# Local attention with the probabilities as weights: queries in the partitions, sums in a column beside the values

**Trace summary.** How to read it: one execution, slowest core, us unless ns; L and a number is a source line. 1 busy time by engine, 2 the same in 40 slices (tenths; PEclk the granted TensorE clock), 3 DMA queues, 4 the chain that set the end, 5 groups by cost and what they waited for, 6 DMA issues and landing times.

```text
span 4261.1 us, 78473 instructions
## 1 busy us (share of the span) xinstructions
PE 3577.6 (84%) x28256; PEld 1949.9 (46%) x28256; DVE 2772.8 (65%) x4579; ACT 2357.1 (55%) x2906; POOL 1500.7 (35%) x1468
## 2 busy tenths in 40 slices
PE   3778788787874799999999999947999999999998
PEld 1222222222222455555555555534555555555555
DVE  4777676776754666676667666545666766676664
ACT  1555555455552456656665666434666566656664
POOL 1101001010102355445544554323544455445543
PEclk7999999999996899999999999968999999999999
DMA  2221212212112001000000001020010001000100
GB/s 47 39 51 35 47 40 42 47 37 45 40 26 71 9 23 33 29 22 27 31 31 22 27 23 34 23 72 8 23 38 24 22 27 37 24 22 27 32 25 28
DMA packets 149350, 139.72 MB, mean 33 GB/s; under 512 B 11420, under 2 KB 147664, under 8 KB 149200
## 3 DMA queue, kind: packets, MB, share of 16 engines
q1 hardware_dynamic: 149200, 137.78, 12.7%
HBM read 70.40 MB, written 33.55 MB: 24 GB/s over the span
## 4 chain that ended last, share of the span: by engine, by line
issue 36%; POOL 24%; PE 6%; DVE 2%; POOLq 1%; ACT 1%; DVEq 0%; ACTq 0%
POOL f_u L1427 6%; POOL f_u L1432 6%; POOL f_hT_l L1443 4%; POOL f_Pl L1451 3%; POOL f_Pl L1453 2%; POOL f_xb L1459 2%; PE f_p L951 1%; PE f_p L1090 1%; POOL f_mark_l L1448 1%; PE f_p L1068 1%; POOL f_qst L1437 1%; PE f_p L1032 1%; DVE f_negm L1312 0%; PE f_p L1043 0%; PE f_p L968 0%
## 5 line engine op out<-in xcount | busy, mean ns | idle before, releaser
L646 DVE TENSOR_REDUCE m_negm<-m_p 128x2 f16<-128x1024 f32 x512 | 605.0, 1220 | 244.2 <-PE m_p L465 215.8
L565 ACT ACTIVATE m_Pr<-m_p 128x1024 f32<-128x1024 f32 x512 | 492.9, 1018 | 266.7 <-PE m_p L483 266.2
L1427 POOL TENSOR_TENSOR f_u<-f_u,f_bt 128x1024 f32<-128x1024 f32 x128 | 302.0, 2359 | 613.3 <-DVE f_bt L1284 613.3
L685 POOL TENSOR_TENSOR m_rc<-m_rc,m_rs 128x1024 f32<-128x1024 f32 x32 | 75.4, 2357 | 974.9 <-DVE m_rs L641 973.3
L492 PE MATMUL m_o<-m_Pr,m_vm 128*32 128x512 f32 x2048 | 364.0, 667 | 17.1 <-ACT m_Pr L565 16.8
L1443 POOL TENSOR_TENSOR f_hT_l<-f_hp,f_hT_h 128x512 f16<-128x512 f32 x192 | 221.6, 1154 | 411.1 <-ACT f_hp L1205 409.9
L951 PE MATMUL f_p<-f_wq_h,f_xT_h 128*128 128x512 f16 x768 | 295.9, 385 | 65.8 <-DVE f_mark_x L1270 49.0
L1197 ACT ACTIVATE f_G<-f_p,f_bias 128x512 f32<-128x512 f32 x192 | 131.4, 684 | 339.1 <-PE f_p L1090 339.1
L1312 DVE TENSOR_REDUCE f_negm<-f_p 128x4 bf16<-128x1024 f32 x256 | 295.8, 1222 | 15.7 <-PE f_p L984 15.7
L465 PE MATMUL m_p<-m_KT,m_QT 48*128 48x512 f16 x1024 | 203.0, 410 | 115.0 <-ACT m_Pr L565 40.5
L1090 PE MATMUL f_p<-f_xhT_h,f_w_h 128*128 128x512 f16 (+1 forms) x768 | 293.5, 382 | 6.9 <-DVE f_mark_h L1379 4.9
(11 more groups left out here) (227 smaller groups left out, 8388.3 us busy)
## 6 DMA issues: line engine op xcount, KB each, us to landing
f_xs<-out SPq DMA_DIRECT2D x32, 512.0 KB, 4.7
f_xr<-out SPq DMA_DIRECT2D x32, 512.0 KB, 3.8
f_xh<-attn_res SPq DMA_DIRECT2D x32, 512.0 KB, 3.9
out<-f_xb SPq DMA_DIRECT2D x32, 512.0 KB, 3.0
m_xin<-in_L_attn_x SPq DMA_DIRECT2D x16, 512.0 KB, 4.2
m_QT<-m_hi SPq DMA_DIRECT2D x128, 64.0 KB
m_KT<-m_hi SPq DMA_DIRECT2D x128, 64.0 KB
out<-m_xn SPq DMA_DIRECT2D x16, 512.0 KB, 6.5
```

The lines of the kernel that those rows point to most:

```text
L565: act.activation(Pr[kt % 2][:, 2 * u:2 * u + 2, :].rearrange("p h t -> p (h t)"), psum[w.slot("M2", g, kt, u)][:, :], ACT.Exp).then_inc(*w ...
L646: dve.tensor_reduce(negm[:, t, pr // 2, :, pr % 2], psum[w.slot("M1", h, u)][:, :].rearrange("p (a k) -> p a k", a=2), AX.X, ALU.max, nega ...
L1427: pool.tensor_tensor(u[t][:], u[t][:], bt[:], ALU.add).then_inc(*bt_used.up(I))
```

**Old kernel.**

| | us |
|---|---|
| time, median of 3 | 4266.92 |
| the profiled execution: time | 4262.84 |
| its span | 4261.1 |
| TensorE (PE) busy | 3577.6 (84%) |
| VectorE (DVE) busy | 2772.8 (65%) |
| ScalarE (ACT) busy | 2357.1 (55%) |
| GpSimd (POOL) busy | 1500.7 (35%) |

**Reference program.**

```python
def local_attention(q, k, v):                       # b, h, n, d = 16, 8, 512, 64
    bq = q.reshape(b, h, w, WINDOW, d) * QK_SCALE
    ...
    bk, bv = (look_around(bk), look_around(bv))     # this window and the one before
    sim = jnp.einsum('bhwid,bhwjd->bhwij', bq, bk)
    sim = jnp.where(mask, -jnp.finfo(sim.dtype).max, sim)
    attn = jax.nn.softmax(sim, axis=-1)
    out = jnp.einsum('bhwij,bhwjd->bhwid', attn, bv)
    return out.reshape(b, h, n, d)
# in _layer
o = local_attention(q, k, v)
o = o.transpose(0, 2, 1, 3).reshape(b, n, INNER)
x = x + o @ wo
```

**Modification.** The product of probabilities and values has the probabilities as weights (128 x 128 f32) and the values with a column of ones as 65 moving columns; the queries come out in the partitions, with their sum in column 64. VectorE takes the reciprocal and multiplies straight from PSUM into `on`; two steps `OT` a batch, each for two pairs, transpose `on`, and ScalarE and VectorE split it. `RD`, `RX`, `OL`, `od` and `X` go. All five engines' lists are changed to suit.

```diff
         "PE": """C.V,0 C.V,1 C.V,2 C.V,3 A.XT C.ST,0 A.QK,0 C.ST,1 A.QK,1 C.ST,2 A.QK,2 C.ST,3 A.QK,3 F.W1,0 F.W1,1 C.L1,0 C.L1,1
-               F.W1,2 C.L1,2 C.L1,3 F.W1,3 F.W1,4 F.W1,5 C.LM F.W2,0 C.L2,0 F.W2,1 F.W2,2 C.L2,1 C.PV,0 C.L2,2 C.RD,0 C.PV,1 C.RX,0
-               C.RD,1 C.L2,3 C.RX,1 C.PV,2 C.RD,2 C.PV,3 C.RX,2 N.XH C.RD,3 C.WO,0 C.RX,3 C.WO,1 C.WO,2 C.WO,3""",
+               F.W1,2 C.L1,2 C.L1,3 F.W1,3 F.W1,4 F.W1,5 C.LM F.W2,0 C.L2,0 F.W2,1 F.W2,2 C.L2,1 C.PV,0 C.L2,2 C.L2,3 C.PV,1 C.PV,2
+               C.OT,0 C.PV,3 N.XH C.OT,1 C.WO,0 C.WO,1 C.WO,2 C.WO,3""",
...
         "DVE": """A.XT A.QK,0 A.QK,1 A.QK,2 A.QK,3 F.W1,0 F.W1,1 C.L1,0 C.L1,1 F.W1,2 C.L1,2 C.L1,3 C.LM A.RN F.W1,3 F.W1,4 F.W1,5
-               F.W2,0 F.W2,1 N.LN F.W2,2 C.RD,0 A.SH,0 C.RX,0 C.OL,0 C.RD,1 C.RX,1 C.OL,1 C.RD,2 C.RX,2 C.OL,2 C.RD,3 N.XH C.RX,3
-               C.WO,0 C.OL,3 C.WO,1 C.WO,2 C.WO,3 A.SH,1 N.ZB A.SH,2 A.SH,3""",
+               F.W2,0 N.LN F.W2,1 F.W2,2 A.SH,0 C.PV,0 C.PV,1 C.PV,2 C.OT,0 C.PV,3 N.XH C.OT,1 C.WO,0 C.WO,1 C.WO,2 C.WO,3 A.SH,1
+               A.SH,2 N.ZB A.SH,3""",
         "POOL": """A.QK,0 A.QK,1 A.QK,2 A.QK,3 F.H1,0 F.H1,1 F.H1,2 A.NM,0 F.H1,3 F.H1,4 F.H1,5 A.SQ,0 C.L2,0 C.L2,1 A.NM,1 C.L2,2 C.L2,3
-               A.SQ,1 A.NM,2 N.LS A.SQ,2 A.NM,3 A.SQ,3""",
-        "SP": """A.XT F.W2,0 C.XR F.W2,1 N.LX F.W2,2 N.XH""",
+               N.LS A.SQ,1 A.NM,2 A.SQ,2 A.NM,3 A.SQ,3""",
+        "SP": """F.W2,0 A.XT N.LX F.W2,1 F.W2,2 C.XR N.XH""",
...
# TensorE, pv
-                for j in range(NT):
-                    n = min(2 * W, T - j * W)
-                    for i in range(2):
-                        h = 2 * hp + i
-                        pe.matmul(ps[i * DH:(i + 1) * DH, j * W:j * W + n], vl[:, j, h * DH:(h + 1) * DH],
-                                  Pl[h % 4][:, 2 * j * W:2 * j * W + n], start=(j == 0), stop=(j == NT - 1), skip_group_check=True)
...
+                for e in range(2):
+                    h = 2 * hp + e
+                    for t in range(NT):
+                        for j in range(max(t - 1, 0), t + 1):
+                            at = 2 * j + t - j
+                            mm = pe.matmul(psum[w.slot("PV", hp)][:, e * T + t * (DH + 1):e * T + (t + 1) * (DH + 1)],
+                                           Pl[h % 4][:, at * W:(at + 1) * W], vl[:, j, h, :], start=(t == 0), stop=(j == t),
                                            skip_group_check=True)
...
+            def ot(I, half):
+                w.wait(w.is_drained("PV", 2 * half + 1), w.is_free("OT", half))
+                for c in (2 * half, 2 * half + 1):
+                    for t in range(NT):
+                        mm = pe.transpose(psum[w.slot("OT", half)][:, (c % 2) * T + t * P:(c % 2) * T + (t + 1) * P],
+                                          on[:, t, c * P:(c + 1) * P], identf[:])
...
# ScalarE (pv, rd and ol go)
+            def ot(I, half):
+                act.wait_ge(*w.is_full("OT", half))
+                act.activation(oT_h[:, 2 * half:2 * half + 2, :].rearrange("p c t -> p (c t)"), psum[w.slot("OT", half)][:, :], ACT.Copy)\
+                    .then_inc(*oT_h_ready.up(I))
...
# VectorE (rd, rx and ol go)
+            def pv(I, hp):
+                dve.wait_ge(*w.is_full("PV", hp))
+                ps = psum[w.slot("PV", hp)][:, :].rearrange("p (e r) -> p e r", e=2)[:, :, 0:NT * (DH + 1)]\
+                    .rearrange("p e (t d) -> p e t d", t=NT)
+                dve.reciprocal(rden[:, hp], ps[:, :, :, DH]).then_inc(*rden_ready.up(I))
+                dve.wait_ge(*rden_ready.now(I))
+                dve.tensor_tensor(on[:, :, hp * P:(hp + 1) * P].rearrange("p t (e d) -> p e t d", e=2), ps[:, :, :, 0:DH],
+                                  rden[:, hp].unsqueeze(3).to_broadcast([P, 2, NT, DH]), ALU.mult).then_inc(*w.frees("PV", hp))
+
+            def ot(I, half):
+                dve.wait_ge(*oT_h_ready.at(I, half + 1))
+                dve.tensor_tensor(oT_l[:, 2 * half:2 * half + 2, :].rearrange("p c t -> p (c t)"), psum[w.slot("OT", half)][:, :],
+                                  oT_h[:, 2 * half:2 * half + 2, :].rearrange("p c t -> p (c t)"), ALU.subtract)\
+                    .then_inc(*w.frees("OT", half))
```

More of the change, by code:

```diff
@@ L766, in layers_phase @@
         "PE": """C.V,0 C.V,1 C.V,2 C.V,3 A.XT C.ST,0 A.QK,0 C.ST,1 A.QK,1 C.ST,2 A.QK,2 C.ST,3 A.QK,3 F.W1,0 F.W1,1 C.L1,0 C.L1,1
-               F.W1,2 C.L1,2 C.L1,3 F.W1,3 F.W1,4 F.W1,5 C.LM F.W2,0 C.L2,0 F.W2,1 F.W2,2 C.L2,1 C.PV,0 C.L2,2 C.RD,0 C.PV,1 C.RX,0
-               C.RD,1 C.L2,3 C.RX,1 C.PV,2 C.RD,2 C.PV,3 C.RX,2 N.XH C.RD,3 C.WO,0 C.RX,3 C.WO,1 C.WO,2 C.WO,3""",
+               F.W1,2 C.L1,2 C.L1,3 F.W1,3 F.W1,4 F.W1,5 C.LM F.W2,0 C.L2,0 F.W2,1 F.W2,2 C.L2,1 C.PV,0 C.L2,2 C.L2,3 C.PV,1 C.PV,2
+               C.OT,0 C.PV,3 N.XH C.OT,1 C.WO,0 C.WO,1 C.WO,2 C.WO,3""",
         "ACT": """C.V,0 C.V,1 C.V,2 C.V,3 A.XT C.ST,0 A.QK,0 C.ST,1 A.QK,1 C.ST,2 A.QK,2 C.ST,3 A.QK,3 F.W1,0 F.W1,1 F.H1,0 F.W1,2
-               F.H1,1 F.W1,3 F.H1,2 F.W1,4 F.H1,3 C.LM F.W1,5 F.H1,4 F.H1,5 A.HI,0 C.L2,0 C.L2,1 C.PV,0 C.L2,2 C.RD,0 C.PV,1 C.OL,0
-               C.RD,1 C.L2,3 C.OL,1 C.PV,2 C.RD,2 A.HI,1 C.PV,3 C.OL,2 N.XH C.RD,3 A.HI,2 C.OL,3 A.HI,3""",
+               F.H1,1 F.W1,3 F.H1,2 F.W1,4 F.H1,3 F.W1,5 C.LM F.H1,4 F.H1,5 A.HI,0 C.L2,0 C.L2,1 C.L2,2 C.L2,3 C.OT,0 A.HI,1 N.XH
+               C.OT,1 A.HI,2 A.HI,3""",
         "DVE": """A.XT A.QK,0 A.QK,1 A.QK,2 A.QK,3 F.W1,0 F.W1,1 C.L1,0 C.L1,1 F.W1,2 C.L1,2 C.L1,3 C.LM A.RN F.W1,3 F.W1,4 F.W1,5
-               F.W2,0 F.W2,1 N.LN F.W2,2 C.RD,0 A.SH,0 C.RX,0 C.OL,0 C.RD,1 C.RX,1 C.OL,1 C.RD,2 C.RX,2 C.OL,2 C.RD,3 N.XH C.RX,3
-               C.WO,0 C.OL,3 C.WO,1 C.WO,2 C.WO,3 A.SH,1 N.ZB A.SH,2 A.SH,3""",
+               F.W2,0 N.LN F.W2,1 F.W2,2 A.SH,0 C.PV,0 C.PV,1 C.PV,2 C.OT,0 C.PV,3 N.XH C.OT,1 C.WO,0 C.WO,1 C.WO,2 C.WO,3 A.SH,1
+               A.SH,2 N.ZB A.SH,3""",
         "POOL": """A.QK,0 A.QK,1 A.QK,2 A.QK,3 F.H1,0 F.H1,1 F.H1,2 A.NM,0 F.H1,3 F.H1,4 F.H1,5 A.SQ,0 C.L2,0 C.L2,1 A.NM,1 C.L2,2 C.L2,3
-               A.SQ,1 A.NM,2 N.LS A.SQ,2 A.NM,3 A.SQ,3""",
-        "SP": """A.XT F.W2,0 C.XR F.W2,1 N.LX F.W2,2 N.XH""",
+               N.LS A.SQ,1 A.NM,2 A.SQ,2 A.NM,3 A.SQ,3""",
+        "SP": """F.W2,0 A.XT N.LX F.W2,1 F.W2,2 C.XR N.XH""",
     }
@@ L806, in tiles_of @@
             "PV": lambda: [(("PV", *r), "pair", 1)],
-            "RD": lambda: [(("RD", *r), "pair", 1)],
-            "RX": lambda: [(("RX", *r), "pair", 1)],
+            "OT": lambda: [(("OT", *r), "pair", 1)],
             "WO": lambda: [(("WO",), "pair", 1 if r[0] == 0 else None)],
@@ L831, in layers_phase @@
         masks, mask0, sel = sb("masks", [P, 2, P], BF16), sb("mask0", [P, 2, P], BF16), sb("sel", [P, H, P], BF16)
-        ones = sb("ones", [P, 32], F32)
-        zeros = sb("zeros", [P, P], BF16)
         xs = sb("xs", [P, NT, D], F32)
@@ L842, in layers_phase @@
         QT, KH, KL = qkt[:, 0:H], qkt[:, H:2 * H], qkt[:, 2 * H:]
-        vl = sb("vl", [P, NT, INNER], F32)
+        vl = sb("vl", [P, NT, H, DH + 1], F32)
         negm, negm4, mT = sb("negm", [P, NT, H], BF16), sb("negm4", [P, NT, P // G32, G32], BF16), sb("mT", [P, T], BF16)
@@ L846, in layers_phase @@
         Pl = [Pall[:, r, :] for r in range(4)]
-        od = [sb(f"od{r}", [P, 2, T], F32) for r in range(2)]
-        den, rden = sb("den", [P, NT, 2], F32), [sb(f"rden{r}", [P, NT, 2], F32) for r in range(2)]
-        X = [sb(f"X{r}", [P, NT, 2, DH], F32) for r in range(2)]
+        rden, on = sb("rden", [P, NP_, 2, NT], F32), sb("on", [P, NT, INNER], F32)
         oT_h, oT_l = sb("oT_h", [P, NP_, T], F16), sb("oT_l", [P, NP_, T], F16)
@@ L873, in layers_phase @@
         bt_used, u_ready, hi_ready, ss_ready, stack_ready = S("bt_used"), S("u_ready"), S("hi_ready"), S("ss_ready"), S("stack_ready")
-        rden_ready, x_ready, oT_h_ready, oT_l_ready = S("rden_ready"), S("x_ready"), S("oT_h_ready"), S("oT_l_ready")
+        rden_ready, oT_h_ready = S("rden_ready"), S("oT_h_ready")
         negm_ready = S("negm_ready")
@@ L883, in layers_phase @@
         const_done, mask_zero, mask_done = [ctx.enter_context(nc.semaphore("f_" + n)) for n in ("const_done", "mask_zero", "mask_done")]
-        N_CONST, N_MASK = 8, 12
+        N_CONST, N_MASK = 7, 12
         out_v = out.rearrange("b (t p) d -> b p t d", p=P)
@@ L1026, in pv @@
                 pe.wait_ge(*w.is_free("PV", hp))
-                ps = psum[w.slot("PV", hp)]
-                for j in range(NT):
-                    n = min(2 * W, T - j * W)
-                    for i in range(2):
-                        h = 2 * hp + i
-                        pe.matmul(ps[i * DH:(i + 1) * DH, j * W:j * W + n], vl[:, j, h * DH:(h + 1) * DH],
-                                  Pl[h % 4][:, 2 * j * W:2 * j * W + n], start=(j == 0), stop=(j == NT - 1), skip_group_check=True)
@@ L1045, in pv @@
                                            skip_group_check=True)
                 mm.then_inc(*w.fills("PV", hp))
```

(17 more changed lines are left out.)

**Estimate beforehand.** TensorE was taken to bound the steady rounds; 2.5 us of waits plus 4 us of its work gave 6.5 us a round, 208 us over 32, less 20 given back: 4267 - 188, about 4080 us, range 4000 to 4170.

**After the run.** Run time went down by 2.5%.

The changed kernel took 4158.1 us (median of 4; 4148.0 to 4161.62) against 4264.07 us before it on the same chip (4260.47 to 4271.48): ratio 0.975, interval 0.9736 to 0.9764. It is 106 us faster. The forecast was 4080 us, with a range that held the time, and 188 us of gain.

What follows compares the result with a forecast made beforehand.

Steps and rivals of the forecast that it cites:

- TensorE bounds the rounds: In the attention layers' steady rounds TensorE, busy 684.64 of 740 us at full clock, was taken as the bound.
- The term of the waits: TensorE's idle time before the transposes of sums and X: 3.6 us a round, about 1 us remaining, 2.5 us gained.
- TensorE's own work: Product, sums and transposes on TensorE: 3.83 us a pair becomes about 2.85 us, 4 us a round gained.
- The amount given back: A tenth of the gain, 20 us, lost where VectorE or GpSimd's masks set the next product's start.
- The slower side: Unhidden f32 load, some 160 ns a record: product 4.5 us a pair, 1.9 us a round lost, about 4330 us; slower 0.05.

**Why the prediction was right in direction and range, and its gain 1.8 times too large.**

- **TensorE bounds the rounds: right.** TensorE is busy 79.69 us of a round of 85.78 us before, and 79.13 of 82.02 us after. What ScalarE and VectorE saved (6.74 and 2.71 us a round) bought nothing by itself: with TensorE freed from waiting for them, while they kept all their old work, the kernel took 4151.21 us.
- **The main cause of the measured 106 us is the waits.** In each round TensorE stood idle for 3.7 us ahead of the transposes of the sums and of the reciprocals, until ScalarE's copies were there. After the change 0.5 us of such waits is left, 3.2 us of the 3.76 us a round. It is shown by the old kernel with the same instructions on TensorE and all its reads of the chain's results replaced by constants: 82.20 us a round, 4151.21 us, against 82.02 us and 4158.1 us for the change.
- **It takes the whole chain, not one wait.** With only the transposes reading constants, the old kernel took 4210.52 us: of 3.7 us a round, 1.8 us came back ahead of `WO`, which waited for the last pair's split, and 0.5 us as a wait for the masks. (`WO` is the output projection behind the attention.) The changed kernel's chain is shorter and frees TensorE of nearly all of it: one reciprocal and one product on VectorE a pair (0.21 and 0.69 us), one step of transposes, one copy and one subtraction for two pairs, with the norm's transposes in between. How much of this is the shorter chain and how much the later place of the transposes in TensorE's list, no run separates.
- **The term of the waits was sized too small.** The prediction took 2.5 us a round, leaving 1 us of wait; 0.5 us is left, and the gain is 3.2 us. It also counted nine rounds of 80 us in 740 us; they are 8.6 of 85.8 us, so that the waits that it read as 3.6 us a round were 3.7 us.
- **The step that failed is TensorE's own work.** The prediction put the new product's records at 85 ns, between the pitches of f32 and f16 transposes (109 and 55 ns), 2.4 us a pair, and so 4 us a round gained. They run at 113 to 117 ns, 3.15 to 3.27 us a pair, longer than the 2.67 us of the old product with its sums. The fewer transposes pay for that. TensorE's busy time fell by 0.56 us a round in place of 4 us, and 0.46 us of this comes with the waits: the old instructions, freed of the waits, are busy for 79.23 us a round, the new ones for 79.13 us. The f32 transposes' 109 ns, which also load 128 f32 columns, was the row to take.
- **Why the pitch is 113 ns.** Not the moving columns: with 128 of them in place of 65 the kernel took 4151.5 us and a record 118 ns, and with 32 or 33 a record took 116 ns at full clock. What those runs held fixed is the f32 load of 128 columns, and the load row is busy without a gap in the product (below), so that the load is the likely limit. A fixed price of every f32 record isn't it: in the kernel before, the sums took 1.00 us for 16 records with weights of 32 columns, 63 ns each. That the pitch shrinks with a narrower load wasn't shown: alternating 64 and 128 columns made a record 155 ns.

```profile
2417.40:2423.60 6.20, 6.20 (x58) 6.20 (x57) 0.90 (x2) 1.84 (x3) 3.55 (x10) 1.00 0.01 3
```

The Trainium skill, "TensorE: Matmul & The Clock Gate", section "LDWEIGHTS (loading the stationary operand)", gives a load as its columns divided by 1.2 in ns, which is 107 ns for 128 columns; the trace's 113 ns a record agrees to within 6 ns. By that rule a load of 64 columns is 53 ns, and the run that alternated 64 and 128 columns, at 155 ns a record, doesn't bear this out. The f16 transposes of the kernel before load 128 columns too and went at 55 ns a record. So the traces of this case bear the rule out for full f32 loads alone.

- **The amount given back.** The prediction took off a tenth for VectorE and GpSimd. In a round of the trace there is the 0.5 us of waits named above and no wait for GpSimd's masks. Its sum also went over 32 rounds alike: 26 rounds gave 3.76 us each, 98 us, and the rest of the kernel the remaining 8 us. That the time still fell in the stated range is in part luck: the work was sized 3.4 us a round too large, and against it stood the waits, 0.7 us too small, and the tenth taken off.
- **The slower side** needed 160 ns a record, and this didn't come. But at 113 ns nothing much is left of the gain in TensorE's own work: with the waits set aside the change is worth some 3 us (26 x 0.10 us, an estimate from the two busy times), and 15 us (26 x 0.56 us) at the most.
- **The new order of the side steps isn't the cause.** Alone on the old kernel, the moved loads and the moved steps that don't belong to the product cost 27 us (4286.64 us against 4259.63 us).

**What to carry to other kernels.**

Where an engine is over 90% busy and still the bound, count the waits inside its stream first, and ask of each whether it would reappear further down the same chain: here freeing the first two waits alone gave 49 us of the 106, and freeing TensorE of the whole chain gave all. For small f32 matmuls price a record by the nearest row that loads the same weights, not by its moving columns. Swapping which operand is the weights can make the matmuls themselves slower and still pay, if the result lands in the layout in which it is normalised.

**What the runs showed of the hardware that wasn't expected.**

- TensorE's granted clock can fall while its row is busy throughout. With 32 or 33 moving columns in 24 of 28 records the clock went from 1.00 (2.4 GHz) to 0.50 (1.2 GHz) in the third of the four products of a round, with TensorE busy 2.00 of 2.00 us and its loads too, and came back only after the f16 matmuls of `WO` had begun; 6.02 us for a product in place of 3.31 us, and 4387.81 us in place of 4158.1 us. With 65 or 128 columns, and the same loads, it stayed at 1.00 in the steady rounds. With 65 columns and 12 of 28 loads only 64 wide it fell to 0.50 again, TensorE busy 3.00 of 3.00 us. The Trainium skill, "TensorE: Matmul & The Clock Gate", section "Part 1: The HAM clock gate (the "warmup" mystery)", says that the clock is set by how busy TensorE has been recently. The trace shows the two levels, but the clock fell while the profile's busy row stood at 100%, so that row isn't the measure by which it falls.
- Half-width weights in 12 of 28 f32 records, alternating with full ones, raised the mean pitch at full clock from between 113 and 117 ns to 155 ns.
- Doubling the moving columns of an f32 matmul from 65 to 128 was free here, 4151.5 against 4158.1 us.
